# The second scan of a two-layer kernel on turns of 64 tokens of both images instead of 128 tokens of one

## What was changed

A turn takes 64 tokens of image 0 on partitions 0 to 63 and 64 tokens of image 1 on partitions 64 to 127; there are still 36 turns. The triangular constants become block diagonal (`upto2`, `beyond2`), the row sums a 64-column matrix (`total2`). Each head's decay has 64 columns, so `decay` is two products of 384 columns, the exponential and `r` are 768 wide, and `m` is written by two instructions, one for each image's columns. B is 32 rows (16 of each image, zeros beside them), C likewise 64 rows, and one state tile of 64 rows holds both images' states; it is read in every turn. Loads and stores are split in two, one for each image. GpSimd makes `xde` ahead of `xd`. The convolution stage first copies the raw steps into the new order in DRAM with four transfers, and its queue waits for them. In the scan the first load of x stands behind the set-up.

```diff
+            for i in range(IMAGES):
+                for part in range(IMAGES):
+                    sp.dma_start(dt_ch[i * CHUNK:(i + 1) * CHUNK].rearrange("p (q a) h -> p a q h", a=IMAGES)[:, part],
+                                 dt_raw[part * CHUNK:(part + 1) * CHUNK, i * NQ:(i + 1) * NQ, :]).then_inc(dt_moved, 16)
+            sp.wait_ge(dt_moved, 16 * IMAGES * IMAGES)
...
-TURNS = NQ * IMAGES
+TURNS = L * IMAGES // P
 LOW = 2 * NS
-ROWS2 = LOW + NS
+ROWS2 = 2 * LOW
+CHUNK = P // IMAGES
+NCH = L // CHUNK
...
-        xc, bt = both("xc", [P, SLOTS, P]), both("bt", [NS, P])
+        xc, bb = both("xc", [P, SLOTS, P]), both("bb", [LOW, P])
         ca, cb = both("ca", [ROWS2, P]), both("cb", [ROWS2, P])
         szt, xin, xo = both("szt", [P, DIN]), both("xin", [P, D]), both("xo", [P, D])
         xs, xdt, xde, xd1 = both("xs", [P, DIN]), both("xdt", [P, DIN]), both("xde", [P, DIN]), both("xd1", [P, DIN])
-        bz, y, state, yts = both("bz", [P, 2 * LOW + NS]), both("y", [P, DIN]), both("state", [ROWS2, D]), both("yts", [P, SLOTS, P])
-        r, gm, m = s.sb("r", [P, HEADS, P]), s.sb("gm", [P, P]), s.sb("m", [P, HEADS, P])
+        bz, y, yts = both("bz", [P, 3 * LOW]), both("y", [P, DIN]), both("yts", [P, SLOTS, P])
+        state = s.sb("state", [ROWS2, D])
+        r, gm, m = s.sb("r", [P, HEADS, CHUNK]), s.sb("gm", [P, P]), s.sb("m", [P, HEADS, P])
...
             def load_x(t):
-                q, b = divmod(t, IMAGES)
-                at = slice(b * L + q * P, b * L + (q + 1) * P)
-                sp.dma_start(xc[b][:, :, :], xbc[0:SLOTS].rearrange("s p t -> p s t")[:, :, at]).then_inc(xc_in[b], 16)
-                sp.dma_start(bt[b][:, :], bc_rows[0:NS, at]).then_inc(xc_in[b], 16)
+                b = t % IMAGES
+                for i in range(IMAGES):
+                    sp.dma_start(xc[b][:, :, rows[i]], xbc[0:SLOTS].rearrange("s p t -> p s t")[:, :, at(t, i)]).then_inc(xc_in[b], 16)
+                    sp.dma_start(bb[b][i * NS:i * NS + NS, rows[i]], xbc[SLOTS][0:NS, at(t, i)]).then_inc(xc_in[b], 16)
 
             def load_c(t):
-                q, b = divmod(t, IMAGES)
-                at = slice(b * L + q * P, b * L + (q + 1) * P)
-                sp.dma_start(ca[b][0:NS, :], bc_rows[NS:2 * NS, at]).then_inc(ct_in[b], 16)
-                sp.dma_start(cb[b][LOW:ROWS2, :], bc_rows[NS:2 * NS, at]).then_inc(ct_in[b], 16)
+                b = t % IMAGES
+                for i in range(IMAGES):
+                    for tile, low in ((ca[b], 0), (cb[b], LOW)):
+                        sp.dma_start(tile[low + i * NS:low + i * NS + NS, rows[i]], xbc[SLOTS][NS:2 * NS, at(t, i)]).then_inc(ct_in[b], 16)
 
             def load_sz(t):
-                q, b = divmod(t, IMAGES)
-                sp.dma_start(szt[b][:, :], szg[b, q]).then_inc(sz_in[b], 16)
+                b = t % IMAGES
+                for i in range(IMAGES):
+                    sp.dma_start(szt[b][rows[i], :], szg[i, t]).then_inc(sz_in[b], 16)
 
             def load_xin(t):
-                q, b = divmod(t, IMAGES)
-                sp.dma_start(xin[b][:, :], xg[b, q]).then_inc(xin_in[b], 16)
+                b = t % IMAGES
+                for i in range(IMAGES):
+                    sp.dma_start(xin[b][rows[i], :], xg[i, t]).then_inc(xin_in[b], 16)
 
             def store(t):
-                q, b = divmod(t, IMAGES)
-                sp.dma_start(og[b, q], xo[b][:, :]).then_inc(xo_out[b], 16)
+                b = t % IMAGES
+                for i in range(IMAGES):
+                    sp.dma_start(og[i, t], xo[b][rows[i], :]).then_inc(xo_out[b], 16)
 
             for tile, src in ((raw[:, :, :], dt_raw), (dtb[:, :], w["dt1_b"]), (alog[:, :], w["a1_log"])):
                 sp.dma_start(tile, src).then_inc(raw_in, 16)
-            for tile, src in ((ident[:, :], c["ident"]), (upto[:, :], c["upto"]), (beyond[:, :], c["beyond"])):
+            for tile, src in ((ident[:, :], c["ident"]), (upto[:, :], c["upto2"]), (beyond[:, :], c["beyond2"]), (total[:, :], c["total2"]),
+                              (upto_c[:, :], c["upto_c"])):
                 sp.dma_start(tile, src).then_inc(tri_in, 16)
+            sp.wait_ge(set_up, SET_UP)
             load_x(0)
-            sp.wait_ge(set_up, SET_UP)
             load_c(0)
...
-                nc.tensor.transpose(px[:, 0, D:D + NS], bt[b][:, :], ident[0:NS, 0:NS])
-                nc.tensor.matmul(px[:, 1, D:BANK], bt[b][:, :], ca[b][0:NS, :], start=True, stop=True).then_inc(x_turned, 1)
+                nc.tensor.transpose(px[:, 0, D:D + LOW], bb[b][:, :], ident[0:LOW, 0:LOW])
+                nc.tensor.matmul(px[:, 1, D:BANK], bb[b][:, :], ca[b][0:LOW, :], start=True, stop=True).then_inc(x_turned, 1)
 
             def sums():
                 pe.wait_ge(prepared, 2)
-                for j, tri in enumerate((upto, beyond, ones)):
-                    ins = nc.tensor.matmul(pd[:, j, 0:NT * HEADS], tri[:, :], da[:, :, HEADS:], start=True, stop=True)
+                for j, (tri, n) in enumerate(((upto, P), (beyond, P), (total, ROWS2))):
...
-                for j in range(3):
-                    ins = nc.tensor.matmul(pd[:, j, :], beyond[:, :], r[:, 4 * j:4 * j + 4, :], start=True, stop=True)
+                for j in range(2):
+                    ins = nc.tensor.matmul(pd[:, j, 0:D], beyond[:, :], r[:, HH * j:HH * j + HH, :], start=True, stop=True)
                 ins.then_inc(d_ready, 1)
 
             def from_state(t):
                 b = t % IMAGES
                 pe.wait_ge(x_copied, t + 1)
                 pe.wait_ge(gm_ready, t + 1)
-                if t >= IMAGES:
-                    pe.wait_ge(updated, t - 1)
+                if t >= 1:
+                    pe.wait_ge(updated, t)
                 for half, ct in enumerate((ca, cb)):
-                    ins = nc.tensor.matmul(px[:, half, 0:D], ct[b][:, :], state[b][:, :], start=True, stop=True)
+                    ins = nc.tensor.matmul(px[:, half, 0:D], ct[b][:, :], state[:, :], start=True, stop=True)
                 ins.then_inc(yoff, 1)
...
-                tile = tile_of(t)
+                    act.wait_ge(tri_in, 80)
                 for h in range(HEADS):
-                    ins = nc.scalar.activation(r[:, h, :], upto[:, :], ACT.Copy, scale=da[:, tile, HEADS + h:HEADS + h + 1])
+                    ins = nc.scalar.activation(r[:, h, :], upto_c[:, :], ACT.Copy, scale=da[:, t, HEADS + h:HEADS + h + 1])
                 ins.then_inc(r_ready, 1)
 
             def decays(t):
                 act.wait_ge(d_ready, t + 1)
-                nc.scalar.activation(pd[:, :, :], pd[:, :, :], ACT.Exp).then_inc(ex_ready, 1)
+                nc.scalar.activation(pd[:, 0:2, 0:D], pd[:, 0:2, 0:D], ACT.Exp).then_inc(ex_ready, 1)
...
-                nc.gpsimd.tensor_tensor(by_head(xde[b]), by_head(xdt[b]), heads(es[:, 1, tile_of(t), :]), ALU.mult).then_inc(xde_ready, 1)
+                nc.gpsimd.tensor_tensor(by_head(xde[b]), by_head(xdt[b]), heads(es[:, 1, t, :]), ALU.mult).then_inc(xde_ready, 1)
 
             for t in range(TURNS):
+                decayed_x(t)
                 skip(t)
-                decayed_x(t)
 
...
-                nc.vector.tensor_tensor(by_head(xdt[b]), by_head(xs[b]), heads(da[:, tile_of(t), 0:HEADS]), ALU.mult).then_inc(xdt_ready, 1)
+                nc.vector.tensor_tensor(by_head(xdt[b]), by_head(xs[b]), heads(da[:, t, 0:HEADS]), ALU.mult).then_inc(xdt_ready, 1)
                 if t >= 1:
                     dve.wait_ge(m_ready, t)
                 nc.vector.tensor_tensor(gm[:, :], px[:, 1, D:BANK], upto[:, :], ALU.mult).then_inc(gm_ready, 1)
                 dve.wait_ge(gm_ready, t + 1)
                 dve.wait_ge(ex_ready, t + 1)
-                nc.vector.tensor_tensor(m[:, :, :].rearrange("p (j h) l -> p j h l", j=3), pd[:, :, :].rearrange("p j (h l) -> p j h l", l=P),
-                                        gm[:, :].rearrange("p (a b l) -> p a b l", a=1, b=1).to_broadcast([P, 3, 4, P]),
-                                        ALU.mult).then_inc(m_ready, 1)
+                for i in range(IMAGES):
+                    ins = nc.vector.tensor_tensor(m[:, :, i * CHUNK:(i + 1) * CHUNK].rearrange("p (j h) l -> p j h l", j=2),
+                                                  pd[:, 0:2, 0:D].rearrange("p j (h l) -> p j h l", l=CHUNK),
+                                                  gm[:, i * CHUNK:(i + 1) * CHUNK].rearrange("p (a b l) -> p a b l", a=1, b=1).to_broadcast([P, 2, HH, CHUNK]),
+                                                  ALU.mult)
+                ins.then_inc(m_ready, 1)
...
-                nc.vector.tensor_tensor(by_head(state[b], HH), by_head(state[b], HH), heads(et[0:ROWS2, tile, :], ROWS2, HH),
+                nc.vector.tensor_tensor(by_head(state, HH), by_head(state, HH), heads(et[:, t, :], ROWS2, HH),
                                         ALU.mult).then_inc(decayed, 1)
...
```

(90 more changed lines are left out.)

## The computation

```python
A_cumsum = jnp.cumsum(A, axis=-1)
L = jnp.exp(segsum(A))
Y_diag = jnp.einsum('bclhn,bcshn,bhcls,bcshp->bclhp', Cm, Bm, L, X)
decay_states = jnp.exp(A_cumsum[:, :, :, -1:] - A_cumsum)
states = jnp.einsum('bclhn,bhcl,bclhp->bchpn', Bm, decay_states, X)
...
new_states = jnp.einsum('bhzc,bchpn->bzhpn', decay_chunk, states)
states, final_state = (new_states[:, :-1], new_states[:, -1])
Y_off = jnp.einsum('bclhn,bchpn,bhcl->bclhp', Cm, states, jnp.exp(A_cumsum))
Y = (Y_diag + Y_off).reshape(b, seqlen, h, p)
...
y = y + x_inner * D_param[None, None, :, None]     # 12 heads of 64 channels
y = (y - mu) * jax.lax.rsqrt(var + 1e-05) * gamma + beta
y = y * jax.nn.silu(z)
y = y @ W_out                                      # 768 -> 384, then added to x
```

## The kernel as it stood

| | us |
|---|---|
| median of 3 runs (4497.12 to 4502.25) | 4498.96 |
| the profiled execution, its own time / its span | 4509.1 / 4507.3 |
| stretch 3880 to 4220 of the scan, 340.00 long: TensorE busy | 340.00 |
| VectorE busy there | 294.88 |
| ScalarE / GpSimd busy there | 167.46 / 77.40 |
| `m` (L2269) waited there for the exponential, 24 times | 27.5 |
| `xo` (L2320) waited there for the product, 24 times | 13.8 |
| granted TensorE clock there / from 3740 to 3790 (the start of the scan) | 1.00 / 0.62 |
| share of the DMA engines busy in the stretch 3880 to 4220 | 0.28 |

### One profiled run, no edit

How to read it: one execution, slowest core, us unless ns; L and a number is a source line. 1 busy time by engine, 2 the same in 40 slices (tenths; PEclk the granted TensorE clock), 3 DMA queues, 4 the chain that set the end, 5 groups by cost and what they waited for, 6 DMA issues and landing times. The chain is left out here.

```text
span 4507.3 us, 52612 instructions
## 1 busy us (share of the span) xinstructions
PE 3703.1 (82%) x17970; PEld 2184.9 (48%) x17970; DVE 3214.5 (71%) x3794; ACT 1954.1 (43%) x3187; POOL 1948.4 (43%) x1167
## 2 busy tenths in 40 slices
PE   4677876787678857768849999999968996999968
PEld 3333333333333423335537777777744554666622
DVE  6799969996999789976753333333353896888865
ACT  4544464445544554431223223223236674444435
POOL 4199927994499629972440000000045562222200
PEclk9799988998899979999869999999989997999989
DMA  4166725774367326775866666666656122222221
GB/s 145 47 217 220 204 99 178 221 220 141 124 227 219 105 65 210 220 218 192 288 256 249 239 234 236 238 234 235 239 176 234 63 78 100 85 85 84 79 78 63
DMA packets 319487, 771.49 MB, mean 171 GB/s; under 512 B 39970, under 2 KB 170134, under 8 KB 315606
## 3 DMA queue, kind: packets, MB, share of 16 engines
q1 hardware_dynamic: 298246, 689.15, 46.9%
q0 software_dynamic: 16128, 66.07, 4.1%
q10 hardware_dynamic: 4944, 14.22, 0.8%
HBM read 615.75 MB, written 153.58 MB: 171 GB/s over the span
## 5 line engine op out<-in xcount | busy, mean ns | idle before, releaser
L825 POOL TENSOR_TENSOR c_cb<-c_h,c_cb 128x768 f32<-128x768 f32 x576 | 1028.1, 1810 | 35.7 <-DVE c_h L798 30.5
L719 PE MATMUL c_py<-c_cb,ss2d_ident 128*128 128x512 f32 (+1 forms) x2304 | 875.1, 514 | 5.9 <-POOL c_cb L825 5.7
L719 PEld LDWEIGHTS c_py<-c_cb,ss2d_ident 128*128 128x128 f32 x2304 | 424.1, 198 | 394.2 <-issue 338.0
L798 DVE TENSOR_TENSOR_SCAN c_h<-c_a,c_carry,c_pb 128x768 f32<-128x768 f32 x288 | 510.1, 1799 | 0.0
L1673 POOL DMA_INDIRECT g_ye<-yd,l_yat x72 | 76.9, 1068 | 995.6 <-DVE g_eps L1588 975.3
L1387 PE MATMUL m_ph<-m_xt,m_wt 128*128 128x256 f16 x4212 | 481.8, 274 | 6.5 <-DMA m_wt<-wsp 5.7
L740 ACT ACTIVATE c_a<-ss2d_dt,ss2d_aneg 128x768 f32<-128x768 f32 x432 | 402.5, 933 | 192.8 <-DVE c_h L798 170.3
L1435 ACT ACTIVATE m_act_out<-m_ph,m_b 128x256 f32<-128x256 f32 x468 | 196.0, 470 | 657.5 <-PE m_ph L1387 657.5
L705 PE MATMUL c_pb<-ss2d_bc,ss2d_sel 96*64 96x512 bf16 (+3 forms) x1152 | 234.1, 354 | 287.4 <-DVE c_h L798 240.5
L1401 PE MATMUL m_py<-m_wt,m_hh 128*128 128x384 f16 x1872 | 462.7, 326 | 0.0
L1387 PEld LDWEIGHTS m_ph<-m_xt,m_wt 128*128 128x128 f16 x4212 | 410.3, 98 | 58.5 <-issue 6.0
(11 more groups left out here) (324 smaller groups left out, 6911.5 us busy)
## 6 DMA issues: line engine op xcount, KB each, us to landing
m_wt<-wsp SPq DMA_DIRECT2D x78, 2304.0 KB, 8.6
c_cb<-cd SPq DMA_DIRECT2D x384, 384.0 KB, 4.1
c_cb<-cd SPq DMA_DIRECT2D x384, 192.0 KB, 3.9
c_bb<-cd SPq DMA_DIRECT2D x96, 384.0 KB, 5.0
xs<-a_zero SPq DMA_DIRECT2D x75, 384.0 KB, 4.6
c_bb<-cd SPq DMA_DIRECT2D x96, 192.0 KB, 4.2
o_wc<-in_wm POOLq DMA_DIRECT2D x24, 768.0 KB, 10.4
wsp<-o_ws POOLq DMA_DIRECT2D x24, 768.0 KB, 7.9
```

The lines of the kernel that those rows point to most:

```text
L719: ins = nc.tensor.matmul(py[:, top:end], ident[:, :], cb[m % CBUFS][:, top:end], start=False, stop=n == NS - 1)
L798: nc.vector.tensor_tensor_scan(h[m % HBUFS][:, :], rate(m), source, carry[:, n:n + 1] if seg else 0.0, ALU.mult, ALU.add).then_inc(scanned, 1)
L825: nc.gpsimd.tensor_tensor(cb[m % CBUFS][:, :], h[m % HBUFS][:, :], cb[m % CBUFS][:, :], ALU.mult).then_inc(weighed, 1)
```

## Timing with the edit

The edit saved 0.9% of the run time.

The kernel after takes 4462.06 us (median of 4 runs, 4453.8 to 4466.5), against 4498.04 us before: a ratio of 0.991, with a 95% interval of 0.9897 to 0.9922. The medians differ by 36 us, and the interval spans 35 to 46 us. The profiled executions differ by 43.2 us (spans 4507.3 and 4464.1).

What follows compares the result with a forecast made beforehand. The prediction took TensorE, never idle in mid-scan, to bound the kernel. 36 turns by 1.3 us gain 47 us, less 4 to 6 us at the start: 4458 us, range 4446 to 4476, with chance 0.93 of faster.

Steps and rivals of the forecast that it cites:

- What bounds the scan: Middle of the scan: TensorE, busy 340.00 of 340.00 us, sets the 14.26 us turn; VectorE waits 1.71 us of it.
- The size of the term: TensorE's decay in each turn: from 2.74 to 1.34 us, so a turn loses 1.3 to 1.4 us, to about 12.9.
- VectorE fits under it: VectorE in each turn: scaling of x 0.96 us, `m` perhaps 0.15 more, about 11.5 us in all, under TensorE's turn.
- The loads hold: Loads in each turn: with a DMA share of 0.28 and two turns of lead, late halved loads were thought unlikely.
- The rival: Halved loads hold TensorE each turn: 15 us a turn, scan loses 27 us, about 4531 us; chance of slower 0.04.
- The start: Start of the scan: row constants wait behind some ten more transfers, about 0.45 us of issue each, losing 4 to 6 us.
- The sum: Whole kernel: 36 turns by 1.3 us gain 47 us, less 4 to 6 us at the start, giving 4458 us.

## Afterwards

### Why the prediction held in the turn and missed at the start

**What bounds the scan: right.** The prediction said that TensorE, busy 340.00 of 340.00 us, sets the turn of 14.26 us, and that its decay products are what the change shortens. The main cause of the 36 us is this one term: the decay's fp32 products went from 3 x 512 to 2 x 384 columns, 2.58 to 1.29 us a turn. TensorE stays busy without a gap after the change too, 300.00 of 300.00 us, so what leaves its list shortens the turn. With those products made twice in the otherwise changed kernel the turn went back from 12.99 to 14.28 us and the time to 4504.79 us, against about 4500 before.

**The size of the term: right in the main, a little high.** A turn was to lose 1.3 to 1.4 us and become about 12.9. It lost 1.27 and became 12.99. The prediction took group lengths from the profile, 2.74 us for six records and 4.03 for twelve. Such a length holds the tail of the last matmul, 0.16 us here, which the next group overlaps (the six decay records start at 4004.85 and the next group at 4007.43). Start to start gives 2.58, and 1.29 after. At a granted clock of 1.00 (2.4 GHz) a record of 512 columns thus takes 0.43 us, and a product of 512 fp32 columns is two records: 0.86 us, or 4.0 cycles a column. The Trainium skill, "FP8 and Floating Point Precision", section "TensorE Precision Notes", says that true FP32 takes 4 passes through the array; the trace agrees.

**VectorE fits under it: right.** The prediction expected 0.96 us for the scaling of x once GpSimd's skip is out of its way, about 0.15 us more for `m` in two instructions, and some 11.5 us of VectorE's work in all. Measured: 0.948 us, 1.82 us for the two against 1.76, and 12.99 less two waits of 1.56, so 11.43 us. But the relief did not make the gain. GpSimd's new order alone, in the kernel before, took 1.17 us off that instruction, added 1.17 us to VectorE's wait, and left the time at 4502.56 us, a ratio of 1.0004. With GpSimd's old order put back in the changed kernel the time was 4458.12 us, inside that kernel's own range (4453.8 to 4466.5); VectorE then has 0.33 us a turn to spare.

**The loads hold: right.** The rival was that halved loads, with runs of 256 bytes, come late and hold TensorE. The DMA share rose from 0.26 to 0.36 over the 35 turns. In the 300 us from 3880 to 4180 the packets went from 27573 to 51669, and those under 512 bytes from 2352 to 42798. Yet each half of x landed a median 2.8 us behind its issue there (3.0 for the whole before), and TensorE, busy 300.00 of 300.00 us, waited for no load.

**The start: this step failed.** The prediction took 4 to 6 us off because the first turn waits for constants (skip weights, gamma and beta) that now stand behind ten more transfers. It read VectorE's wait for them as a wait of the whole start. The first scaling of x did come 4.3 us later behind the last convolution store (22.94 against 18.61 us), as forecast. But the first product within a block waits for that and for another chain as well: first loads of x and C, their turning, the decay sums, the decay, the exponential. That product starts 27.0 us behind the store both before and after. With the constants issued eight transfers earlier in the changed kernel the scaling came 3.5 us sooner and the product still at 27.1 us. The chain that counts, in the kernel before (first fence, store at 3749.42) and in the changed one (second fence, store at 3752.86):

```profile
3770.13 2.81 PE L2051 MATMUL s_pd<-s_r,s_beyond 128*128 128x512 f32 x6 [1.66 <-ACT s_et L2153]
3772.98 1.44 ACT L2169 ACTIVATE s_pd<-s_pd 128x1536 f32<-128x1536 f32 x1 [3.00 <-PE s_pd L2051]
3774.52 1.76 DVE L2269 TENSOR_TENSOR s_m<-s_pd,s_gm 128x1536 f32<-128x1536 f32 x1 [3.69 <-ACT s_pd L2169]
3776.42 5.35 PE L2074 MATMUL s_py<-s_xdt,s_m 128*128 128x64 f32 x24 [1.99 <-DVE s_m L2269]
```

```profile
3775.43 1.53 PE L2063 MATMUL s_pd<-s_r,s_beyond 128*128 128x384 f32 x4 [1.66 <-ACT s_et L2165]
3775.80 0.96 DVE L2274 TENSOR_TENSOR s_xdt<-s_xs,s_da 128x768 f32<-128x768 f32 x1 [9.82 <-DMA s_beta<-in_beta]
3776.99 0.80 ACT L2180 ACTIVATE s_pd<-s_pd 128x768 f32<-128x768 f32 x1 [1.71 <-PE s_pd L2063]
3777.89 1.82 DVE L2281 TENSOR_TENSOR s_m<-s_pd,s_gm 128x768 f32<-128x768 f32 x2 [0.92 <-ACT s_pd L2180]
3779.86 5.27 PE L2086 MATMUL s_py<-s_xdt,s_m 128*128 128x64 f32 x24 [1.22 <-DVE s_m L2281]
```

The turning of x starts 2.2 us later behind the store (14.26 against 12.09), since more transfers stand ahead of it, and the decay 1.86 us later (22.57 against 20.71). The narrower decay, 1.53 for 2.81 us, and exponential, 0.80 for 1.44, give that back. So the cost on this chain was there and fell where the change itself had made room: the first turn's shorter decay paid for it and gained nothing.

**The sum.** The forecast was 47 us gained (36 turns by 1.3) less about 5, 4458 us, and the median came to 4462.06 us. The traces show 46.7 us gained from the last convolution store to the last output (557.0 to 510.3), and nothing lost on the way in. Of these, 42.0 us lie in the 35 turns behind the first output, which hold 33 decays, 1.27 us each. The 5 us taken off have no counterpart there, so the total landed as near as it did partly by luck: the profiled kernel after issues its last convolution store 3.4 us later, and single runs differ by more than 5 us. The other 4.6 us lie between the first product within a block and the first output, 35.5 us before and 30.9 after, at nearly the same granted clock (0.68 and 0.67). Two decays stand in this stretch, so some of the 4.6 is the change: 2.6 us at two times 1.29 us, an estimate from the full clock. How the rest divides is open, because the length also depends on when the clock comes back. The kernel before with GpSimd's order changed needs only 27.9 us there with the same instructions on TensorE, at a granted clock of 0.88; the changed kernel with its constants issued earlier needs 27.9 at 0.76. The former, whole stretch:

```profile
3773.90:3801.80 27.90, 25.91 (x109) 15.46 (x109) 18.58 (x27) 13.74 (x38) 6.48 (x4) 0.88 0.15 43
```

That kernel's products within a block take 3.25 us in the second turn, where the kernel before (second fence) shows 5.35:

```profile
3787.33 3.25 PE L2074 MATMUL s_py<-s_xdt,s_m 128*128 128x64 f32 x24 [1.95 <-issue]
```

```profile
3792.59 5.35 PE L2074 MATMUL s_py<-s_xdt,s_m 128*128 128x64 f32 x24 [1.95 <-issue]
```

In the kernel before the granted clock was 0.50 (1.2 GHz) while this group ran, 0.22 us a record; at 1.00 (2.4 GHz), in the middle of the scan, the same 24 records take 2.89 us. TensorE stands idle for 23.5 us (before) or 26.7 us (after) ahead of the scan's first product, and how soon the full clock comes after that differed from run to run. That the new order brings it sooner is not shown, as that kernel's time did not fall.

The stages ahead of the scan end at different times as well: the last convolution store is issued anywhere between 3743.1 and 3754.2 us in the six profiled executions, which changed nothing that runs there but the copy of the steps. No cost of the copy shows. From the first matmul of the convolution to its last store it is 257.3, 257.7, 258.9 and 259.0 us in the four executions with the copy, and 257.6 and 258.0 in the two without. The two longest, 258.9 and 259.0, are those whose first matmuls there are spaced 0.64 us for 5.9 us, against 4.0 us before, so the longer time goes with a later rise of the clock; whether the copy has a part in that is open. So a few us of start and up to some ten of the earlier stages lie over every single run, and 36, 42 and 43 us (the medians of the changed kernel and of the one with GpSimd's old order, and the spans) cannot be told apart.

### What to carry to other kernels

Where an engine is busy without a gap, price a change by the starts of its groups, not by their lengths, and take only what leaves that engine's list; relief of another engine turns into waiting, here 1.17 us for 1.17 us. A later arrival at the start of a stage costs nothing unless the wait for it ends last (here 4.3 us later cost nothing), so follow both chains that meet at the first instruction that needs both. Block length in a chunked scan is a knob: the decay matrix grows with it, so halving the block and putting two images on one tile halved those columns with no more turns.

### What the runs showed of the hardware

- A VectorE product of two SBUF tiles of 128x768 takes 0.95 us alone and 2.12 to 2.15 us when GpSimd's product of two SBUF tiles started half a us earlier. At the start of the scan, where GpSimd started at 3768.02 and VectorE at 3768.03, it takes 2.60. In the kernel before it ends 0.81 us behind GpSimd's instruction both times (3770.63 against 3769.82, 4007.82 against 4007.01), so nearly all of its work comes after GpSimd's. The other way round, in the second turn of the kernel before, VectorE started first, at 3787.33, took 0.96, and GpSimd's instruction behind it 2.58 instead of 1.81. The Trainium skill, "SBUF — State Buffer", section "Who interferes with whom", says that a VectorE instruction with two SBUF inputs contends with a GpSimd instruction that reads SBUF, and that issue order decides who blocks. The trace agrees on both.
- VectorE's `m`, which reads PSUM and one SBUF tile, keeps its 0.95 us each (1.82 for the pair) while GpSimd's skip runs from 4003.48 to 4005.29 beside it. The same section says that an instruction with at most one SBUF input, outside the two-port modes, doesn't contend; the trace agrees on this too: behind the decayed x the skip runs beside `m`, and neither gets longer (the skip takes 1.82 us on average, against 1.81 before).
- More rows cost TensorE nothing to be seen: the first of the two products with the state takes 0.91 us on 64 rows as on 48.
